# Expert weights split early, a ring of eight for the residuals, and query and key stacks in 8 transfers of 6 KB runs

## The chip, the core and the metric

One core of one Trainium2 chip runs the whole program. The metric is the device time of one execution in microseconds (us). The engines are TensorE (PE), VectorE (DVE), ScalarE (ACT), GpSimd (POOL) and SyncE (SP), which only issues transfers. Sixteen DMA engines carry all transfers: those that SyncE issues stand in queue q1, ScalarE's in q10, GpSimd's indirect ones in q0.

## What is computed

A small language-model tower over 64 x 128 token ids, 192 wide. Names are shortened.

```python
x = turns[ids]                                  # (64, 128, 8)
emb = einsum('bstp,tpd->bsd', x[..., None] ** arange(5), poly) + pos_table[:128]
h = (emb - mean) * rsqrt(var + 1e-12) * gamma + beta

q1, k1, v1 = qkv(layernorm(h), W_qkv1)          # 12 heads of 16
q2, k2, _  = qkv(layernorm(h), W_qkv2)
a = softmax(q1 @ k1.T / 4) - lam * softmax(q2 @ k2.T / 4)
o = (a @ v1).transpose(0, 2, 1, 3).reshape(B, N, 192)
h = h + rmsnorm(o) * norm_w @ W_proj + b_proj

t = layernorm(h)                                # 4 experts, one chosen per token
top = argmax(t @ Wg + bg)
y = gelu(t @ W1[e] + b1[e]) @ W2[e] + b2[e]     # e = 0..3, hidden 768
h = h + y[top]
```

## The kernel before, in words

The 64 rows of 128 tokens are worked off in 32 groups of two. Every float32 factor of the large products is split into a high and a low float16 part, and three products of the parts stand for one.

**The attention loop.** `over_steps` runs 41 steps, from FIRST = -4 to LAST = 36, each with twelve slots. All steps are written out. A plan for each engine (`PE_PLAN`, `ACT_PLAN`, `DVE_PLAN`, `POOL_PLAN`) names for each task its slot and its offset: a task with offset +2 works in step s on group s+2. So the steps -4 to -1 fill a pipeline, steps 0 to 31 are full or nearly so, and the last ones drain it. Each engine walks through its own list in this order and waits on semaphores; what stands behind a wait on its engine waits too.

**Queries and keys.** TensorE multiplies xT by wqkv into three PSUM banks (L722); ScalarE copies them to `qkh` as float16 (helper line L886, slots 10, 0 and 3), VectorE subtracts to get `qkl` (L1317, slots 11, 0 and 4). Both have 128 partitions, six tiles and 256 tokens; tiles 0 to 2 are the queries and 3 to 5 the keys. SyncE writes them to `qk_dram` (`to_dram`, L407: first four tiles, then two) and reads them back as stacks (`stack`, L412): `Qs` holds in partitions 0 to 47 of each half the high, high and low parts of the queries, `Ks` the high, low and high parts of the keys, so that one product over 48 rows is the whole split product. A ring of three holds them. Each group has 6 + 6 stack transfers of 96 KB, each into 16 partitions with 12 runs of 512 B in each. SyncE's order in a step is: negated maxima of the first block (`neg_max`), two spills, query stack, negated maxima of the second block, key stack.

**Scores twice.** In S (L785, lag of 6 slots) TensorE forms scores, VectorE takes maxima of 512 of them at a time (L1191, twelve in a step); the negated maxima are transposed to `nmT` and SyncE writes them as row 48 of `Qs` (L429, two transfers of 12 rows of 256 B for each block). In T (L798, lag of 18 slots) TensorE forms the transposed scores with that row; ScalarE exponentiates them (L945); products with the values follow (L825). T waits for the nmT transfers at its slots 6 and 0, S for the stacks at slot 6 (`ops_in`, L779).

**The residual.** GpSimd writes `hb`, the embedding plus the projection's bias (L604, slot 8, offset +3), for all 64 rows in one tensor. VectorE adds it in h1 (L1345, slot 9, offset -3).

**The expert weights.** In slot 4 of step 32 ScalarE issues the load of all four experts' weights (5.4 MB) into the part of `hb` that is read out by then. From step 33 on ScalarE copies high parts (L886) and VectorE subtracts low parts (L1147, L1151); the high and low parts of W2 lie in the memory of `Ks`. Two of the experts are subtracted after the table of tiles is made (L1410). The 14 small constants are issued by ScalarE in slot 4 of step -3, after the task powersT of slot 1.

**The experts.** GpSimd scatters each token's row to its expert's region in memory (`routed`); free places are padded. 35 tiles of 256 rows follow: load, transpose, product, gelu, product, indirect write to the output (L632).

## Time and profile before

| | |
|---|---|
| median of 3 runs | 967.27 us (964.12 to 969.87) |
| the profiled execution | 966.11 us |
| its span, first to last instruction | 964.4 us |
| mean granted TensorE clock | 0.948 |
| TensorE busy | 811.9 us (84%) |
| VectorE busy | 748.8 us (78%) |
| ScalarE busy | 629.9 us (65%) |
| GpSimd busy | 578.3 us (60%) |

Busy shares are means over stages with different limits. The table by stretches of time tells more: the ramp to about 110 us, the full loop to 600, the passage to 706, the expert tiles to the end. In it an engine that is busy for nearly the whole stretch sets the pace there. A transfer is busy in no engine's row: it shows in the queues' packets and as a wait of the instruction that needs it. Times of single instructions come from the order of time (the timeline).

### The profile page before, as it was taken

What the parts mean: (1) busy time and instruction counts of PE and PEld (TensorE: products, weight loads), DVE (VectorE), ACT (ScalarE), POOL (GpSimd) and SP (SyncE); (2) the same over time, 40 slices, a digit from 0 to 9 for tenths busy, and PEclk for the clock granted to TensorE, in tenths of its full rate; (3) what the DMA queues carried; (4) which work ended last, traced back from release to release, by engine and by line L of the source; (5) the groups of instructions that cost most, each with busy time, mean ns of one, the idle gap of its engine ahead of it and who ended that gap; (6) DMA issues with size and microseconds to landing.
All of it is one profiled execution on the core that took longest, in us unless ns stands there. A gap on an engine that the chain in (4) does not pass through costs nothing.

```text
span 964.4 us, 35148 instructions
## 1 busy us (share of the span) xinstructions
PE 811.9 (84%) x11931; PEld 635.0 (66%) x11932; DVE 748.8 (78%) x2085; ACT 629.9 (65%) x1409; POOL 578.3 (60%) x974
## 2 busy tenths in 40 slices
PE   1658899998999999999998999845179999999994
PEld 0446667776767777777776777633168787788884
DVE  1677899999999999999999999744556666666663
ACT  0336788888888888888888888756244444445451
POOL 7875777887787788788788775335502322323232
PEclk9968999999999999999999999886579999999998
DMA  3274556765665765665665665472232222323220
GB/s 82 63 123 103 116 102 142 145 119 133 147 127 125 141 140 121 147 139 124 132 140 113 143 150 129 101 194 91 111 98 82 92 85 77 99 75 97 80 80 6
DMA packets 157315, 108.82 MB, mean 113 GB/s; under 512 B 17652, under 2 KB 146790, under 8 KB 157174
## 3 DMA queue, kind: packets, MB, share of 16 engines
q1 hardware_dynamic: 141554, 79.94, 37.0%
q0 software_dynamic: 9504, 19.68, 7.5%
q10 hardware_dynamic: 6116, 7.36, 2.7%
q8 instruction: 84, 1.38, 0.7%
q14 instruction: 57, 0.47, 0.2%
HBM read 59.91 MB, written 47.20 MB: 111 GB/s over the span
## 4 chain that ended last, share of the span: by engine, by line
PE 47%; DVE 17%; issue 11%; DMA 8%; ACT 6%; POOL 6%; SPq 3%; ACTq 0%; DVEq 0%; POOLq 0%
PE s_bank L863 6%; PE t_bank L863 6%; PE misc L722 6%; DMA Qs_all<-nmT 6%; PE o_bank L875 6%; PE misc L875 6%; DVE nm L1191 5%; PE misc L678 3%; DVE qkl L1317 3%; PE o_bank L825 3%; PE misc L686 3%; PE s_bank L785 3%; PE misc L738 2%; PE t_bank L798 2%; DVE bst L1156 1%
## 5 line engine op out<-in xcount | busy, mean ns | idle before, releaser
L945 ACT ACTIVATE probs<-t_bank 128x512 f32<-128x512 f32 x384 | 227.8, 597 | 95.9 <-PE t_bank L798 90.9
L1191 DVE TENSOR_REDUCE nm<-s_bank 128x4 f16<-128x512 f32 x384 | 253.4, 677 | 30.4 <-PE s_bank L785 29.6
L632 POOL DMA_INDIRECT out_dram<-xn,tokens x70 | 72.8, 1041 | 187.3 <-DVE xn L1438 176.0
L722 PE MATMUL misc<-xT,wqkv 128*128 128x256 f16 x960 | 128.6, 284 | 22.0 <-DVE o L1292 15.5
L722 PEld LDWEIGHTS misc<-xT,wqkv 128*128 128x128 f16 x960 | 92.0, 101 | 45.4 <-DVE o L1292 18.1
L567 POOL DMA_INDIRECT routed<-row,slot_i x64 | 64.0, 1000 | 65.4 <-DVE slot_i L1310 53.1
L785 PE MATMUL s_bank<-Ks_all,Qs_all 48*128 48x128 f16 x1536 | 78.2, 222 | 20.7 <-DVE nm L1191 20.6
L798 PE MATMUL t_bank<-Qs_all,Ks_all 49*128 49x128 f16 x1536 | 76.8, 220 | 17.8 <-DMA Qs_all<-nmT 13.4
L1420 DVE CAST Qs_all<-probs 128x512 f16<-128x512 f32 x105 | 47.1, 449 | 49.2 <-ACT probs L1059 49.2
L886 ACT ACTIVATE xT<-misc 128x768 f16<-128x768 f16 x50 | 41.9, 838 | 66.4 <-PE misc L678 66.4
L785 PEld LDWEIGHTS s_bank<-Ks_all,Qs_all 48*128 48x128 f16 x1536 | 44.4, 95 | 54.0 <-DVE nm L1191 34.4
L738 PE MATMUL misc<-ident,ot 128*128 128x128 f32 x384 | 72.1, 298 | 6.8 <-ACT nmT L886 3.5
L1422 DVE TENSOR_TENSOR Qs_all<-probs,Qs_all 128x512 f16<-128x512 f32 x105 | 73.1, 696 | 3.6
L587 POOL DMA_INDIRECT turn<-in_L_tok_turns_dram,ids x64 | 65.7, 1026 | 17.1 <-issue 17.1
L1317 DVE TENSOR_TENSOR qkl<-misc,qkh 128x512 f16<-128x512 f32 x96 | 64.5, 672 | 7.2 <-ACT qkh L886 7.2
L886 ACT ACTIVATE oT<-misc 128x768 f16<-128x768 f16 x49 | 39.5, 807 | 43.7 <-PE misc L678 43.7
L886 ACT ACTIVATE qkh<-misc 128x512 f16<-128x512 f32 x96 | 56.6, 589 | 16.3 <-PE misc L722 16.3
L798 PEld LDWEIGHTS t_bank<-Qs_all,Ks_all 49*128 49x128 f16 x1536 | 51.3, 96 | 23.0 <-DMA Qs_all<-nmT 16.0
L886 ACT ACTIVATE ot<-o_bank 128x384 f32<-128x384 f32 x128 | 64.3, 502 | 1.4 <-PE o_bank L825 1.4
L738 PEld LDWEIGHTS misc<-ident,ot 128*128 128x128 f32 x384 | 40.8, 144 | 27.3 <-ACT nmT L886 9.3
L875 PE MATMUL o_bank<-Ks_all,Qs_all 128*128 x648 | 58.1, 247 | 0.0
L522 POOL TENSOR_TENSOR rs<-var,mhalf 128x6 f32<-128x6 f32 x41 | 55.8, 1361 | 3.4
(188 smaller groups left out, 1994.2 us busy)
## 6 DMA issues: line engine op xcount, KB each, us to landing
Qs_all<-qk_dram SPq DMA_DIRECT2D x192, 96.0 KB
Ks_all<-qk_dram SPq DMA_DIRECT2D x192, 96.0 KB
row<-routed SPq DMA_DIRECT2D x35, 400.0 KB, 3.2
qk_dram<-qkh SPq DMA_DIRECT2D x32, 256.0 KB
qk_dram<-qkl SPq DMA_DIRECT2D x32, 256.0 KB
qk_dram<-qkh SPq DMA_DIRECT2D x32, 128.0 KB, 1.9
qk_dram<-qkl SPq DMA_DIRECT2D x32, 128.0 KB, 2.2
hb<-in_L_ffn_W_dram ACTq DMA_DIRECT2D x1, 2304.0 KB, 22.2
```

The lines of the kernel that those rows point to most:

```text
L632: pool.indirect_dma_start(out=out.rearrange("b s d -> (b s) d"), out_offset=bass.IndirectOffsetOnAxis(ap=tokens[:, c, j:j + 1], axis=0), i ...
L722: mm = pe.matmul(m[:, half * GT:half * GT + GT], wqkv[:, r, part, t * P:t * P + P], xT[:, k, :], start=i == 0, stop=i == len(TERMS) - 1)
L738: mm = pe.transpose(m[:, c * P:c * P + P], ot[w % 2][:, c * P:c * P + P], ident[:, :])
L785: mm = pe.matmul(s_bank[a][:, i * P:i * P + P], Qs[at.par(off)][rows, p, n], Ks[at.par(off)][rows, p, n], start=True, stop=True)
L798: mm = pe.matmul(t_bank[a][:, i * P:i * P + P], Ks[at.par(off)][rows, p, n], Qs[at.par(off)][rows, p, n], start=True, stop=True)
L863: mm = pe.matmul(bank_[:, (t - 2 * k) * GT:(t - 2 * k + 1) * GT], w1f[:, bass.ds(at_w, P)], xe[at.par(0, 2)][:, ck, :], start=i == 0, stop ...
L875: mm = pe.matmul(y_bank[c][:, j * D:j * D + D], hid[:, c, x, k, j * P:j * P + P], w2f[:, bass.ds(e_down * (2 * HT * D) + (w * HT + k) * D, ...
L886: nc.scalar.activation(dst, src, ACT.Copy).then_inc(done, 1)
L945: nc.scalar.activation(probs[k % PROBS][:, :], t_bank[k % 2][:, :], ACT.Exp, scale=SCALE)\
L1191: V.tensor_reduce(nm[at.par(off)][:, b, k % 2, 4 * (cc // 2):4 * (cc // 2) + 4], s_bank[k % 2][:, :].rearrange("n (i m) -> n i m", i=4), A ...
L1317: V.tensor_tensor(qkl[:, 2 * t:2 * t + 2, :].rearrange("p t n -> p (t n)"), misc[BANK_OF[f"F{4 + t}"]][:, :], qkh[:, 2 * t:2 * t + 2, :].r ...
L1422: V.tensor_tensor(hid[:, c, 1, 2 * k:2 * k + 2, :], g, hid[:, c, 0, 2 * k:2 * k + 2, :], ALU.subtract).then_inc(S["hl_set"], 1)
```

## The change

Three things are changed together.

- The stacks. `qk_dram` gets the layout [3, part, side, 128, 3 x 256], so a spill writes 1,536 B per partition, three tiles at a time: queries first, keys second. The columns of wqkv are ordered so that one head's row number d stands on four neighbouring partitions i, and the twelve columns of a stack are three tiles for each of these. A stack row is then one run of 6,144 B. Where a half has two parts in the order high, low, both go in one transfer of 32 rows (source dimensions: part, d, run), the second high part in one of 16: two of each for the queries and two of each for the keys, 8 in all. T and S read the heads, and the maxima write, in the new order.
- `hb` becomes a ring of eight groups; GpSimd waits for h1 of the group that had the place.
- The expert weights have a staging tensor for one expert and tensors of their own. In slot 0 of step -4 ScalarE waits for the first loads, issues expert 0's load, the constants and one write of pads. In slot 7 of steps -3 to 0 ScalarE copies an expert's high parts, VectorE subtracts the low ones in slot 8, and in slot 11 of steps -3 to -1 ScalarE issues the next expert's load.

```diff
-STAGE = EXPERTS * 2 * HIDDEN + EXPERTS * HIDDEN // P * D
+KEEP = 8
...
+def kept(group):
+
+    return group % KEEP * GB
...
     a, b = k % 2, k // CH
-    return slice(64 * a, 64 * a + depth), 4 * (k % CH // 2) + i, slice(b * P, b * P + P)
+    return slice(64 * a, 64 * a + depth), 3 * i + k % CH // 2, slice(b * P, b * P + P)
...
-        hb = sb("hb", [P, NB, D], F32)
+        hb = sb("hb", [P, KEEP * GB, D], F32)
...
-        stage = hb[:, 0:STAGE // D, :].rearrange("p n d -> p (n d)")
...
+        stage = sb("stage", [P, 2 * HIDDEN + HT * D], F32)
+        stage1 = stage[:, 0:2 * HIDDEN].rearrange("p (r h) -> p r h", r=2)
+        stage2 = stage[:, 2 * HIDDEN:]
         w1f = sb("w1f", [P, EXPERTS * 4 * HIDDEN], F16)
-        w2f = Ks_all[:, :].rearrange("p c t n -> p (c t n)")
+        w2f = sb("w2f", [P, EXPERTS * 2 * HT * D], F16)
...
-        qk_dram = nc.dram_tensor("qk_dram", [3, 2, QK, GT], F16, kind="Internal").ap()
+        qk_dram = nc.dram_tensor("qk_dram", [3, 2, 2, P, 3 * GT], F16, kind="Internal").ap()
...
-            return cols.rearrange("p (q a i d) -> p q a i d", a=2, i=4, d=HD)[:, :, a]
+            return cols.rearrange("p (q a i d) -> p q a d i", a=2, i=4, d=HD)[:, :, a]
...
-            return cols.rearrange("p (q i a d) -> p q i a d", a=2, i=4, d=HD)[:, :, :, a]
+            return cols.rearrange("p (q a d i) -> p q a d i", a=2, i=4, d=HD)[:, :, a]
...
-                    to_dram(c, 0, 4, S["scr_w1"])
+                    to_dram(c, 0, S["scr_w1"])
                     apart(sp, S["qkh_set"], v_qk)
                     apart(sp, S["qkl_set"], v_qk)
-                    to_dram(c, 4, 6, S["scr_w2"])
+                    to_dram(c, 1, S["scr_w2"])
...
-                    stack(c, 0, (0, 0, 1))
+                    stack(c, 0)
                 neg_max(at, 1, v_nm[1])
                 if at.active(1):
-                    apart(sp, S["scr_w1"], v_scr)
                     apart(sp, S["scr_w2"], v_scr)
-                    stack(c, 1, (0, 1, 0))
+                    stack(c, 1)
...
-                    sp.dma_start(qk_dram[c, part].rearrange("(t p) n -> p t n", p=P)[:, t0:t1], t[:, t0:t1, :])\
+                    sp.dma_start(qk_dram[c, part, side], t[:, 3 * side:3 * side + 3, :].rearrange("p t n -> p (t n)"))\
                         .then_inc(done, 16)
...
-            def stack(c, side, parts):
+            def stack(c, side):
+
+                into = (Qs, Ks)[side][c].rearrange("p t n -> p (t n)")
+                both_at, high_at = ((0, 2 * HD), (HD, 0))[side]
                 for a in range(2):
-                    for r, part in enumerate(parts):
-                        rows = slice(64 * a + HD * r, 64 * a + HD * r + HD)
-                        src = qk_dram[c, part, side * 2 * D:(side + 1) * 2 * D].rearrange(
-                            "(p a d) n -> a d p n", a=2, d=HD)[a]
-                        dst = (Qs[c] if side == 0 else Ks[c])[rows, :, :]
-                        sp.dma_start(dst, src)\
-                            .then_inc(ops_in[c], 16)
+                    both = qk_dram[c, :, side].rearrange("h (a d i) m -> a h d (i m)", a=2, d=HD)[a]
+                    sp.dma_start(into[64 * a + both_at:64 * a + both_at + 2 * HD, :], both).then_inc(ops_in[c], 16)
+                    sp.dma_start(into[64 * a + high_at:64 * a + high_at + HD, :], both[0]).then_inc(ops_in[c], 16)
...
-                    pool.tensor_tensor(hb[:, bass.ds(at.val(off, GB, 0), GB), :], h0[:, :, :], mid(bproj[:, :], GB),
+                    ge(pool, S["h1_set"], upto(at.const + off - KEEP + 1, GB))
+                    pool.tensor_tensor(hb[:, kept(at.const + off):kept(at.const + off) + GB, :], h0[:, :, :], mid(bproj[:, :], GB),
...
-                            ge(pe, ops_in[at.par(off)], at.turned(off, 12 * 16))
+                            ge(pe, ops_in[at.par(off)], at.turned(off, 8 * 16))
...
+            def load_expert(e):
+
+                act.wait_ge(S["ffn_set"], 2 * e)
+                nc.scalar.dma_start(stage1[:, 0, :], w1[e, 0:P, :]).then_inc(S["ffn_in"], 16)
                 for r in (0, TAIL):
...
+                    nc.scalar.dma_start(stage1[r:r + TAIL, 1, :], w1[e, P:D, :]).then_inc(S["ffn_in"], 16)
+                nc.scalar.dma_start(stage2.rearrange("p (k d) -> p k d", d=D), w2[e].rearrange("(k p) d -> p k d", p=P))\
+                    .then_inc(S["ffn_in"], 16)
+
+            def expert_high(e):
+
+                act.wait_ge(S["ffn_in"], 64 * (e + 1))
+                copy(w1s[:, e, :, 0, :], stage1[:, :, :], S["w1h_set"])
+                copy(w2s[:, e, 0, :], stage2, S["w2h_set"])
...
-                    if at.it is None and (at.const, slot) == (FIRST + 1, 4):
+                    if (at.const, slot) == (FIRST, 0):
+                        act.wait_ge(S["emb_in"], 5 * 16)
+                        act.wait_ge(S["w_in"], 6 * 16)
+                        load_expert(0)
                         load_constants()
-                    if at.it is None and (at.const, slot) == (NG, 4):
-                        load_expert_weights()
-                    expert_weights(at, slot)
+                        act.wait_ge(S["small_set"], 5)
+                        nc.scalar.dma_start(routed[EXPERTS * CAP:ROWS].rearrange("(p j) w -> p j w", j=2), row[3][:, :, :])\
+                            .then_inc(S["pads_out"], 16)
+                    if slot == 7 and FIRST + 1 <= at.const < FIRST + 1 + EXPERTS:
+                        expert_high(at.const - FIRST - 1)
+                    if slot == SLOTS - 1 and FIRST + 1 <= at.const < FIRST + EXPERTS:
+                        load_expert(at.const - FIRST)
...
+            def expert_low(e):
+
+                dve.wait_ge(S["w1h_set"], e + 1)
+                V.tensor_tensor(w1s[:, e, :, 1, :], stage1[:, :, :], w1s[:, e, :, 0, :], ALU.subtract)\
+                    .then_inc(S["ffn_set"], 1)
+                dve.wait_ge(S["w2h_set"], e + 1)
+                V.tensor_tensor(w2s[:, e, 1, :], stage2, w2s[:, e, 0, :], ALU.subtract).then_inc(S["ffn_set"], 1)
...
+                    if slot == 8 and FIRST + 1 <= at.const < FIRST + 1 + EXPERTS:
+                        expert_low(at.const - FIRST - 1)
...
-                    V.tensor_reduce(nm[at.par(off)][:, b, k % 2, 4 * (cc // 2):4 * (cc // 2) + 4],
+                    V.tensor_reduce(nm[at.par(off)][:, b, k % 2].rearrange("n (i q) -> n i q", q=3)[:, :, cc // 2],
...
-                            in1=hb[:, bass.ds(at.val(off, GB, b), 1), :].rearrange("n o d -> n (o d)"),
+                            in1=hb[:, kept(at.const + off) + b, :],
...
-            expert_weights(4, 5, 6, 7)
             dve.wait_ge(S["table_set"], 2)
```

## Rows read from the trace of the kernel before

**Rows 1.** Busy time by stretch: stretch, us, each engine's busy us, clock, DMA share, GB/s

```profile
48.00:72.00 24.00, 14.32 (x109) 9.49 (x107) 17.33 (x52) 7.25 (x15) 17.26 (x33) 0.70 0.72 120
72.00:96.00 24.00, 20.58 (x296) 15.20 (x295) 16.93 (x38) 15.26 (x34) 12.10 (x22) 0.80 0.50 105
...
110.00:600.00 490.00, 452.66 (x7878) 350.35 (x7877) 465.72 (x1403) 415.44 (x965) 384.38 (x677) 1.00 0.61 133
636.00:706.00 70.00, 24.80 (x316) 17.91 (x316) 31.80 (x103) 31.36 (x52) 29.37 (x40) 0.61 0.48 146
```

**Rows 2.** Timeline of SyncE, query stacks of groups 0 and 31: start us, us

```profile
42.54 3.37 SPq L420 DMA_DIRECT2D Qs_all<-qk_dram  x6
...
605.25 2.73 SPq L420 DMA_DIRECT2D Qs_all<-qk_dram  x6
```

**Rows 3.** The page's queues (packets, MB, share) and issues (KB each, us to landing)

```profile
q1 hardware_dynamic: 141554, 79.94, 37.0%
...
qk_dram<-qkh SPq DMA_DIRECT2D x32, 128.0 KB, 1.9
```

**Rows 4.** Waits, whole span, then 600 to 706 us: us in total, times, longest

```profile
PE t_bank L798 <- DMA Qs_all<-nmT: 13.4, 9, 7.1
...
PE t_bank L798 <- DMA Qs_all<-nmT: 8.1, 3, 7.1
```

**Rows 5.** Queues and issues from 640 to 665 us

```profile
q1 hardware_dynamic: 48, 0.01, 0.2%
...
Qs_all<-nmT SPq DMA_DIRECT2D x2, 3.0 KB
```

**Rows 6.** Queues from 300 to 400 us (two rows) and 750 to 850 us (one)

```profile
q1 hardware_dynamic: 22451, 10.58, 51.2%
q0 software_dynamic: 1088, 2.50, 10.6%
...
q1 hardware_dynamic: 2076, 5.88, 19.3%
```

**Rows 7.** All DMA engines together, 636 to 646 us in 40 slices, GB/s

```profile
GB/s 137 287 246 295 393 332 332 356 369 418 406 381 356 344 319 406 393 406 356 283 270 253 230 170 219 230 308 330 330 335 285 302 232 295 357 404 383 258 258 209
```

**Rows 8.** Ramp: timeline of SyncE and ScalarE, and the landing of wst loads

```profile
7.10 0.61 SPq L374 DMA_DIRECT2D wst<-in_L_attn_W_qkv_dram  x1
...
wst<-in_L_attn_W_qkv_dram SPq DMA_DIRECT2D x2, 96.0 KB, 5.2
...
14.48 0.38 ACT L886 ACTIVATE powersT<-misc 40x256 f32<-40x256 f32 x1 [12.41 <-PE misc L702]
...
21.99 0.36 ACTq L904 DMA_DIRECT2D b_sb<-in_L_ffn_b_dram  x1
```

**Rows 9.** Timeline of ScalarE at the end of the expert loads' issues

```profile
636.25 0.65 ACTq L919 DMA_DIRECT2D hb<-in_L_ffn_W_dram  x1
637.00 1.08 ACT L945 ACTIVATE probs<-t_bank 128x512 f32<-128x512 f32 x2 [2.70 <-issue]
```

**Rows 10.** Groups of instructions by shape: busy us, mean ns of one, idle before

```profile
L1147 DVE TENSOR_TENSOR w1f<-hb,w1f 128x1536 f16<-128x1536 f32 x4 | 7.1, 1764 | 0.0
L886 ACT ACTIVATE w1f<-hb 128x1536 f16<-128x1536 f32 x4 | 5.9, 1475 | 0.0
L1151 DVE TENSOR_TENSOR Ks_all<-hb,Ks_all 128x1152 f16<-128x1152 f32 x4 | 5.8, 1461 | 0.0
...
L886 ACT ACTIVATE Ks_all<-hb 128x1152 f16<-128x1152 f32 x4 | 4.6, 1153 | 0.0
```

**Rows 11.** The group of GpSimd's 128x256 subtraction, and one of it in time

```profile
L532 POOL TENSOR_TENSOR os<-oo,os 128x256 f16<-128x256 f32 x32 | 23.0, 719 | 0.0
...
669.57 2.18 POOL L532 TENSOR_TENSOR os<-oo,os 128x256 f16<-128x256 f32 x1
```

**Rows 12.** Passage: a piece of the chain of waits, and VectorE's last subtraction

```profile
643.88 7.99 DMA Qs_all<-nmT
...
701.03 1.34 DVE L1151 TENSOR_TENSOR Ks_all<-hb,Ks_all 128x1152 f16<-128x1152 f32 x1
```

More of the change, by code:

```diff
@@ L286, in build @@
         pad_at = sb("pad_at", [1, EXPERTS], I32)
[L289 to L292 removed]
+        stage = sb("stage", [P, 2 * HIDDEN + HT * D], F32)
+        stage1 = stage[:, 0:2 * HIDDEN].rearrange("p (r h) -> p r h", r=2)
+        stage2 = stage[:, 2 * HIDDEN:]
         w1f = sb("w1f", [P, EXPERTS * 4 * HIDDEN], F16)
[L294 removed]
+        w2f = sb("w2f", [P, EXPERTS * 2 * HT * D], F16)
         w1s = w1f[:, :].rearrange("p (e r x h) -> p e r x h", e=EXPERTS, r=2, x=2)
[L296 removed]
+        w2s = w2f[:, :].rearrange("p (e x n) -> p e x n", e=EXPERTS, x=2)
         hid = Qs_all[:, :].rearrange("p c t n -> p (c t n)")[:, 0:4 * HT * GT].rearrange("p (c x k n) -> p c x k n", c=2, x=2, k=HT)
@@ L906, in load_constants @@
                 assert n == CONSTS
-            def load_expert_weights():
-                act.wait_ge(S["h1_set"], STAGE // D)
-                act.wait_ge(S["small_set"], 5)
-                nc.scalar.dma_start(routed[EXPERTS * CAP:ROWS].rearrange("(p j) w -> p j w", j=2), row[3][:, :, :])\
-                    .then_inc(S["pads_out"], 16)
-                nc.scalar.dma_start(stage1[:, :, 0, :], w1[:, 0:P, :].rearrange("e p h -> p e h")).then_inc(S["ffn_in"], 16)
-                for r in (0, TAIL):
-                    nc.scalar.dma_start(stage1[r:r + TAIL, :, 1, :], w1[:, P:D, :].rearrange("e p h -> p e h"))\
-                        .then_inc(S["ffn_in"], 16)
-                nc.scalar.dma_start(stage2.rearrange("p e (k d) -> p e k d", d=D),
-                             w2.rearrange("e (k p) d -> p e k d", p=P)).then_inc(S["ffn_in"], 16)
@@ L922, in expert_weights @@
-            def expert_weights(at, slot):
-                e = {(NG + 1, 8): 0, (NG + 2, 5): 1, (NG + 2, 7): 2, (NG + 2, 9): 3}.get((at.const, slot))
-                if at.it is None and e is not None:
-                    act.wait_ge(S["ffn_in"], 64)
-                    act.wait_ge(S["t_ready"], NCH * NG)
-                    copy(w1s[:, e, :, 0, :], stage1[:, e], S["w1h_set"])
-                    copy(w2s[:, e, 0, :], stage2[:, e], S["w2h_set"])
-                if at.it is None and at.const == LAST and slot == SLOTS - 1:
-                    nc.scalar.activation(sq[0:1, 0, 0:1], sumsq[0:1, 0:1], ACT.Gelu).then_inc(S["w2h_set"], 1)
+            def load_expert(e):
+                act.wait_ge(S["ffn_set"], 2 * e)
+                nc.scalar.dma_start(stage1[:, 0, :], w1[e, 0:P, :]).then_inc(S["ffn_in"], 16)
+                for r in (0, TAIL):
+                    nc.scalar.dma_start(stage1[r:r + TAIL, 1, :], w1[e, P:D, :]).then_inc(S["ffn_in"], 16)
+                nc.scalar.dma_start(stage2.rearrange("p (k d) -> p k d", d=D), w2[e].rearrange("(k p) d -> p k d", p=P))\
+                    .then_inc(S["ffn_in"], 16)
@@ L941, in step @@
+                    if slot == SLOTS - 1 and FIRST + 1 <= at.const < FIRST + EXPERTS:
+                        load_expert(at.const - FIRST)
+                    if (at.const, slot) == (LAST, SLOTS - 1):
+                        nc.scalar.activation(sq[0:1, 0, 0:1], sumsq[0:1, 0:1], ACT.Gelu).then_inc(S["w2h_set"], 1)
                     off, k = chunk_of(slot, LAG_T)
@@ L1139, in prepare @@
                         .then_inc(S["setup_dve"], 1)
-            def expert_weights(*parts):
-                for part in parts:
-                    e = part // 2
-                    if part % 2 == 0:
-                        dve.wait_ge(S["w1h_set"], e + 1)
-                        V.tensor_tensor(w1s[:, e, :, 1, :], stage1[:, e], w1s[:, e, :, 0, :], ALU.subtract)\
-                            .then_inc(S["ffn_set"], 1)
-                    else:
-                        dve.wait_ge(S["w2h_set"], e + 1)
-                        V.tensor_tensor(w2s[:, e, 1, :], stage2[:, e], w2s[:, e, 0, :], ALU.subtract)\
-                            .then_inc(S["ffn_set"], 1)
+            def expert_low(e):
[4 more added lines that the diff above has]
+                V.tensor_tensor(w2s[:, e, 1, :], stage2, w2s[:, e, 0, :], ALU.subtract).then_inc(S["ffn_set"], 1)
             def stats(src, st, st_sem):
@@ L1175, in step @@
                     finish(at, slot)
+                    if slot == 8 and FIRST + 1 <= at.const < FIRST + 1 + EXPERTS:
+                        expert_low(at.const - FIRST - 1)
                     begin(at, slot + 1)
                     finish(at, slot + 1)
-                    if (at.const, slot) == (NG + 2, 4):
-                        expert_weights(0, 1)
-                    if (at.const, slot) == (NG + 3, 4):
-                        expert_weights(2, 3)
             def maxima(at, slot):
```

6 lines of the change are left out of this document (1 added, 5 removed).

## The prediction

> **What bounds the kernel now.** I read the table of windows first [rows 1]. From 110 to 600 us, where the attention loop is full, VectorE is busy 465.7 of 490 us (95%), TensorE 452.7 at a full clock, and the DMA engines 61%. VectorE sets the step there. The step is 18.15 us: SyncE issues the query stack of group 0 at 42.54 us and that of group 31 at 605.25 [rows 2], 562.7 us for 31 steps. The ramp (0 to 110 us) and the passage to the experts (636 to 706 us, VectorE busy 31.8 of 70) are chains of waits with every engine part idle [rows 1]; the expert tiles after 707 us are TensorE's.
>
> Second, the queues. Queue 1 (SyncE's) moved 141,554 packets [rows 3]; 12 x 192 packets of each group are the 512 B rows of the stacks. Third, waits: TensorE waited 13.4 us for the nmT transfers, which lie in the queue behind a stack, 8.1 of it after 600 us [rows 4]. So stacks cost the full loop about 5 us today, and their cover is large: the K stack of a group is issued ten slots before its first use.
>
> **Stacks: which engines carry a transfer.** The rows let me count. A transfer posts its data packets and one completion packet for each DMA engine that takes part. From 640 to 665 us queue 1 holds two nmT transfers of 12 rows each and nothing else, and it moved 48 packets [rows 5]: 24 rows and 24 completions, 12 per transfer, not 16. The total agrees. Each group has 12 stack transfers (192+16 packets), two of 512+16, two of 256+16 and four nmT of 12+12: 4,192, times 32 is 134,144. 37 loads and pad writes of 128+16 give 5,328, and the set-up, counted by its shapes, 2,082: 64+16 for x_in, 40+10 for poly_sb, four of 128+16, and the six loads of wst with two or three rows a partition (400, 272, twice 208, twice 144). The sum is 141,554, the row's number exactly; with 16 completions for each nmT it would be 512 more. So a transfer is cut by its outermost count (12 rows: 12 engines; 40: 10; 16, 64 or 128: 16).
>
> The new stack has four transfers per group whose source is [2 (high, low), 16, 3072]: its outermost count is 2, beside 32 partitions. The only cut that both sides allow is in two. No row shows a count below 10, so the ends are two engines and sixteen; I take two, since every transfer in the count followed its outermost number. (The Trainium skill, DMA: Bandwidth & Descriptors, section "Why a DMA increments its semaphore by 16 and not by 1", says the same: the largest number up to 16 that divides the slowest dimension of both sides, on the lowest-numbered engines. The 48 packets agree with it; no run here shows its case of two yet. By the same page's advice to coalesce alone, the change would be a gain: its time is that of the first rival.)
>
> **The price of that.** Per group each of the two engines gets 4 x 16 = 64 rows of 6,144 B, plus 4 rows of the four transfers that sixteen engines share: 68 rows. What does a 6 KB row take? Queue 1 took 51.2% of 1,600 engine-us for 22,451 packets of 471 B on average, 36.5 ns each, and 19.3% for 2,076 packets of 2,832 B, 149 ns each [rows 6]. The straight line (0.0476 ns per byte) gives 307 ns for 6,144 B and 87 ns for 1,536 B. The other end is the best slice of the weight load, 418 GB/s over sixteen engines, 26.1 GB/s for one [rows 7]: 235 ns. I take 250 ns, near the fast end, because two engines alone don't compete for memory as sixteen did in that slice. 68 x 0.25 = 17.0 us. Beside it in the same queue: the spill of qkh and qkl (32 rows of 1.5 KB per engine, 2.8 us), the indirect transfers of queue 0 (10.6% of a step, 1.9 us) [rows 6], and one gap: the query stack waits on scr_w1, whose transfers now lie behind the previous key stack, so the queue runs dry for an issue and a landing, 1.9 us as the 128 KB spill shows [rows 3]. Together 6.6 us. Step: 17.0 + 6.6 = 23.6 us, against 18.15. Over 31 steps that is +169 us. Ends: 235 ns gives 22.6 us (+138), 307 ns 27.5 us (+290); without the gap and with queue 0 beside the stacks it could be 3.8 us less (+51).
>
> (The Trainium skill, SBUF — State Buffer, section "Door 1: The DMA port swizzle", measured 27.6 GB/s where one port is written. By it a row takes 223 ns, the step is 21.8 us and the whole 1,091 us.)
>
> VectorE's cover of 18 us is thus gone; who waits is TensorE at the nmT waits of slots 0 and 6 and at the stack wait of slot 6, then ScalarE (probs) and VectorE (maxima). SyncE issues 8 instead of 12 transfers, 1.8 us less at 0.46 each (six took 2.73), on a queue that waits for others between them [rows 2]: nothing. The maxima write nm with a stride of three, the same elements by the same count: nothing.
>
> **Ring of eight for hb.** GpSimd waits in slot 8 for h1 of group s-5, which VectorE finished two steps before: nothing, where ends could be two extra sequencer instructions, under 0.1 us a step on an engine that is busy 384 of 490 us [rows 1].
>
> **Set-up.** ScalarE now waits in step -4 for the last wst load: issued at 7.10, landing about 5.2 us later, 12.3 us [rows 8]. Then it issues four expert loads (2.6 us, one as long as the 0.65 at 636.25 [rows 9]), the 14 constants (14.48 to 22.35, 7.9 us [rows 8]) and the pads (0.4): to 23.2 us. Behind them on ScalarE stands powersT of step -3, now at 14.48 us [rows 8]. TensorE's F2, VectorE's statistics and GpSimd's R1 and H0 wait for it: +8.7 us, with no cover. Then for each expert 2.6 us of ScalarE copies (1.475 and 1.153) and 3.2 us of VectorE subtractions (1.764 and 1.461) [rows 10] in a chain that has little slack. GpSimd's 128x256 subtraction took 2.18 us beside such a VectorE subtraction where its mean is 0.72 [rows 11], so H0 stretches too. Experts 0 and 1 fall before the first stack: +3 us each (0 to 8). ScalarE's wait for an expert's load (1.35 MB, some 8 us) holds xT and qkh behind it; in steps -1 and 0 this lies under the longer step, but 84 KB per engine of each load go through the same two engines: 4.4 us at 19 GB/s, +8.7 for two.
>
> **Passage to the experts.** Gone there: the wait for the nmT transfers of 643.88, 7.99 us beside the weight load [rows 12] (about 2 without it, as a small spill lands): -6; ScalarE's issues, with 2.70 us idle ahead of the exponential at 637.00 [rows 9]: -2.7; one copy of each kind on the chain [rows 10]: -2.6; two stretched GpSimd subtractions, 1.5 and about 2 [rows 11]: -3.5. The four VectorE subtractions after the table end at 702.4 us [rows 12], while the first rows of a tile were issued at 701.2 and take 4 to 5 us: nothing. Sum -15, of which I count -14 (ends -8 and -17): something late always stands next, here the routed writes. The last groups' nmT still lie behind two-engine stacks: +3.
>
> **Sum.** The profiled execution took 966.1 us (span 964.4 and 1.7 around), 1.2 under the median of 967.3. 966.1 + 169 + 8.7 + 6 + 8.7 - 14 + 3 = 1,147.5 us.
>
> **Rivals.** (a) All sixteen engines carry the wide transfers after all. Then the queue has 12 rows per engine and step instead of 68, nmT no longer waits behind stacks (-5 in the loop), the ramp costs 8.7 + 6 + 3 and the passage gives 14: 965 us, 945 to 985 by the ends of those terms. It decides if the cut goes by the 32 partitions. For it: all wide transfers seen so far used sixteen. Against it: the 12 of nmT, whose other side is one partition. This one ends at no change, and on its faster side.
> (b) Two engines, and TensorE's clock falls. In the ramp, after waits, the granted clock was 0.70 and then 0.80, where the full loop had 1.00 [rows 1]. Its work of a step is 16.8 us at the full clock (452.7 / 27 steps); at a granted 0.75 that is 22.4 us, which no longer fits beside the waits. I put the step at 26.5 us, +90: 1,237 us. It decides once the waits for nmT and the stacks are long enough to take the clock down. Against it: they come in several short pieces a step.
> (c) Two engines, each row at the line's 307 ns: 1,268 us. It is the upper end of the forecast's own term.
>
> **How the numbers follow.** Forecast 0.65, (b) 0.20, (a) 0.12, other 0.03. The forecast's own range is 1,030 to 1,270 by the ends above, most of it between 1,060 and 1,270; with (b) the range is 1,060 to 1,290 and leaves out (a) and the tails, about 2 in 10. A measurement of this kernel tells some 0.5% (5 us) from no change: slower 0.90, same 0.06, faster 0.04, all of the latter two from (a).
>
> **What would show it.** Queue 1 should have 37,362 packets if the wide transfers post 2 completions, 39,154 if 16 (29,952 or 31,744 of the groups and 7,410 of the rest). The share of the sixteen engines should fall although the queue is never empty; nmT waits should lead TensorE's list with hundreds of us; powersT should start near 23 us; query stacks should be 23.6 us apart; no copies of w1f should stand after 640 us. I am wrong if stacks are 18 us apart, if rows of 6 KB are cut into smaller packets that spread, or if the step grows without waits for nmT or the stacks.

## The result, and the profile after

The changed kernel took 1150.85 us (median; 1149.04 to 1154.27), the kernel before on the same chip 966.31 (964.12 to 969.87): ratio 1.191, 95% interval 1.188 to 1.196. The forecast was 1147.5 us. Its profiled execution has a span of 1149.4 us, against 964.4.

The page of the changed kernel, busy time (us, share, instructions), the two queues (packets, MB, share of 16 engines) and the chain's share by engine:

```profile
PE 877.9 (76%) x11931; PEld 672.2 (58%) x11932; DVE 746.8 (65%) x2085; ACT 634.3 (55%) x1409; POOL 585.0 (51%) x974
...
q1 hardware_dynamic: 37362, 79.93, 20.8%
q0 software_dynamic: 9504, 19.68, 5.2%
...
PE 46%; DMA 24%; ACT 8%; issue 8%; DVE 5%; SPq 3%; POOL 3%; ACTq 1%; DVEq 0%; POOLq 0%
```

VectorE is as busy as before in all (748.8 us then), so it only waits longer. Queue 1 moves the same 79.9 MB as in [rows 3] with a quarter of the packets and a little over half the share (20.8% against 37.0%), and still the kernel is slower. A mean share over sixteen engines does not tell that two of them carry most of it.

The table by stretches, the full loop; it answers to [rows 1]:

```profile
110.00:600.00 490.00, 388.43 (x5889) 289.73 (x5889) 345.21 (x1037) 313.26 (x721) 295.89 (x523) 0.86 0.29 99
```

No engine is busy for as much as 80% of it, the DMA engines for 29% on average. A stage in which none of these is full is a chain of waits, for each other or for something without a row of its own, as two of the DMA engines. TensorE's own longest sum of waits from 110 to 800 us is this one (us in total, times, longest); it answers to [rows 4], where this wait cost 13.4 us in the whole span:

```profile
PE t_bank L800 <- DMA Qs_all<-nmT: 123.1, 29, 5.0
```

SyncE's timeline gives the step. First issues of the query stacks of groups 0 and 31 (they answer to [rows 2]), then one step of its list:

```profile
56.48 0.73 SPq L421 DMA_DIRECT2D Qs_all<-qk_dram  x1
...
802.02 0.67 SPq L421 DMA_DIRECT2D Qs_all<-qk_dram  x1
```

```profile
319.18 0.67 SPq L421 DMA_DIRECT2D Qs_all<-qk_dram  x1
...
323.58 1.59 SPq L430 DMA_DIRECT2D Qs_all<-nmT  x2
325.21 0.66 SPq L421 DMA_DIRECT2D Ks_all<-qk_dram  x1
...
336.43 1.57 SPq L430 DMA_DIRECT2D Qs_all<-nmT  x2
...
344.03 0.67 SPq L421 DMA_DIRECT2D Qs_all<-qk_dram  x1
```

The 31 steps take 745.5 us, 24.05 each (18.15 before). The profile's chain of waits for one step:

```profile
323.44 0.12 ACT nmT L888
323.58 0.81 SPq L430
324.43 8.53 DMA Qs_all<-nmT
333.01 0.61 PE t_bank L800 x8
...
338.42 1.57 PE misc L724 x10
...
342.38 0.69 DVE qkl L1311
...
348.43 0.81 SPq L430
349.28 7.76 DMA Qs_all<-nmT
```

The second block's nmT is issued 4.4 us after the query stack, stands behind its rows on the two engines, and lands at 333.0, 13.8 us after that stack's first issue. TensorE goes on at once, and 11.1 us later its products, the subtraction and the spill have led to the next query stack (344.03). So this step, 24.85 us, is 13.8 + 11.1. The profile's chain itself does not run through the query stack: after the subtraction it goes over TensorE and ScalarE to the next nmT's issue (348.43), since the profile knows only that this transfer was under way, not what it stood behind. That its 7 to 9 us (7.0 to 8.6 from 150 to 650 us) come from the query rows ahead of it is what e5 and e10 test.

| span, us | before | after | difference | forecast |
|---|---|---|---|---|
| to the query stack of group 0 | 42.5 | 56.5 | +13.9 | +14.7 |
| 31 steps | 562.7 | 745.5 | +182.8 | +177.7 |
| stack of group 31 to the first row load | 95.9 | 83.1 | -12.8 | -11 |
| expert tiles | 263.3 | 264.2 | +1.0 | 0 |

### The profile page after: what moved, and what is told of

Its sections match the earlier page's. It is cut to its first block, busy times and chain, and to the rows that moved or that the text cites. A ratio compares the mean times of both kernels' runs of the same rounds, so it can differ in the third digit from the quotient of the medians.

```text
span 1149.4 us, 35020 instructions
## 1 busy us (share of the span) xinstructions
PE 877.9 (76%) x11931; PEld 672.2 (58%) x11932; DVE 746.8 (65%) x2085; ACT 634.3 (55%) x1409; POOL 585.0 (51%) x974
## 3 DMA queue, kind: packets, MB, share of 16 engines
q1 hardware_dynamic: 37362, 79.93, 20.8%
## 4 chain that ended last, share of the span: by engine, by line
PE 46%; DMA 24%; ACT 8%; issue 8%; DVE 5%; SPq 3%; POOL 3%; ACTq 1%; DVEq 0%; POOLq 0%
DMA Qs_all<-nmT 21%; PE s_bank L865 5%; PE t_bank L865 5%; PE misc L877 5%; PE o_bank L877 5%; PE misc L724 4%; PE misc L740 4%; PE o_bank L827 4%; PE s_bank L787 3%; PE t_bank L800 3%; PE misc L680 3%; PE misc L688 3%; SPq L430 2%; ACT xT L888 2%; DVE qkl L1311 2%
## 5 line engine op out<-in xcount | busy, mean ns | idle before, releaser
L800 PE MATMUL t_bank<-Qs_all,Ks_all 49*128 49x128 f16 x1536 | 86.7, 240 | 130.8 <-DMA Qs_all<-nmT 129.1
L724 PE MATMUL misc<-xT,wqkv 128*128 128x256 f16 x960 | 142.4, 304 | 22.8 <-DVE o L1286 12.6
L800 PEld LDWEIGHTS t_bank<-Qs_all,Ks_all 49*128 49x128 f16 x1536 | 58.5, 106 | 137.5 <-DMA Qs_all<-nmT 134.5
L724 PEld LDWEIGHTS misc<-xT,wqkv 128*128 128x128 f16 x960 | 99.2, 109 | 52.5 <-DVE o L1286 15.3
L787 PE MATMUL s_bank<-Ks_all,Qs_all 48*128 48x128 f16 x1536 | 84.0, 235 | 23.2 <-DVE nm L1185 14.1
L740 PE MATMUL misc<-ident,ot 128*128 128x128 f32 x384 | 87.2, 347 | 1.5 <-DVE o L1277 0.8
L787 PEld LDWEIGHTS s_bank<-Ks_all,Qs_all 48*128 48x128 f16 x1536 | 47.7, 100 | 60.4 <-issue 23.8
L588 POOL DMA_INDIRECT turn<-in_L_tok_turns_dram,ids x64 | 65.6, 1025 | 17.1 <-issue 17.1
L888 ACT ACTIVATE qkh<-misc 128x512 f16<-128x512 f32 x96 | 56.9, 593 | 29.7 <-PE misc L724 26.9
L827 PE MATMUL o_bank<-probs,Vl 128*17 128x128 f32 x1536 | 71.4, 333 | 0.3 <-issue 0.3
L740 PEld LDWEIGHTS misc<-ident,ot 128*128 128x128 f32 x384 | 49.1, 168 | 21.7 <-issue 13.1
L877 PE MATMUL o_bank<-w2f,Qs_all 128*128 x648 | 57.8, 247 | 0.0
```

What stands on the lines that cost most here:

```text
L724: mm = pe.matmul(m[:, half * GT:half * GT + GT], wqkv[:, r, part, t * P:t * P + P], xT[:, k, :], start=i == 0, stop=i == len(TERMS) - 1)
L740: mm = pe.transpose(m[:, c * P:c * P + P], ot[w % 2][:, c * P:c * P + P], ident[:, :])
L787: mm = pe.matmul(s_bank[a][:, i * P:i * P + P], Qs[at.par(off)][rows, p, n], Ks[at.par(off)][rows, p, n], start=True, stop=True)
L800: mm = pe.matmul(t_bank[a][:, i * P:i * P + P], Ks[at.par(off)][rows, p, n], Qs[at.par(off)][rows, p, n], start=True, stop=True)
L827: mm = pe.matmul(o_bank[32 * j:32 * j + HD + 1, (k % 3) * P:(k % 3) * P + P], (Vx if w % 2 == 0 else Vl)[c][:, b, head, :], probs[k % PROB ...
L877: mm = pe.matmul(y_bank[c][:, j * D:j * D + D], hid[:, c, x, k, j * P:j * P + P], w2f[:, bass.ds(e_down * (2 * HT * D) + (w * HT + k) * D, ...
```

## The experiments

"Group 0" is the start of its query stack, the step is the mean of the 31 that follow, the passage runs from group 31's query stack to the first row load; all from SyncE's timeline of each run. The kernels e5, e6 and e9 to e11 were executed once each, e3 twice (1199.28 and 1215.66 us; its rows are those of the second), e1, e2, e4, e7 and e8 three to ten times. Executions of one kernel lie up to 16 us apart, so a few us between two spans mean little.

| kernel | group 0 | step | passage | span |
|---|---|---|---|---|
| before | 42.5 | 18.15 | 95.9 | 964.4 |
| after | 56.5 | 24.05 | 83.1 | 1149.4 |
| e1, sixteen engines | 57.1 | 18.14 | 76.8 | 960.5 |
| e2, queries on sixteen | 56.4 | 18.52 | 81.0 | 975.9 |
| e3, keys on sixteen | 57.7 | 26.05 | 84.4 | 1213.7 |
| e4, experts and ring alone | 55.5 | 18.41 | 76.8 | 967.3 |
| e5, half of the queries on sixteen | 56.9 | 20.02 | 80.7 | 1022.1 |
| e6, e3 with the keys held back | 56.3 | 23.08 | 82.7 | 1118.8 |
| e7, e1 with late constants | 51.0 | 18.11 | 78.8 | 954.2 |
| e8, stacks on sixteen alone | 44.2 | 17.97 | 93.9 | 959.6 |
| e9, nmT ahead of the queries | 56.8 | 28.70 | 84.5 | 1296.0 |
| e10, nmT by ScalarE | 56.3 | 22.35 | 88.6 | 1101.9 |
| e11, stacks on two alone | 43.5 | 23.88 | 99.7 | 1147.9 |

**e1: the same bytes and runs, on sixteen engines.** The wide transfer gets the row number d (16) as its outermost dimension, the part inside it. For the keys the high part is read twice by the wide transfer, and the low part comes by the narrow one.

```diff
-                    both = qk_dram[c, :, side].rearrange("h (a d i) m -> a h d (i m)", a=2, d=HD)[a]
...
+                    high, low = (qk_dram[c, h, side].rearrange("(a d i) m -> a d (i m)", a=2, d=HD)[a] for h in range(2))
+                    if side == 0:
+                        wide = qk_dram[c, :, side].rearrange("h (a d i) m -> a d h (i m)", a=2, d=HD)[a]
+                    else:
+                        wide = high.unsqueeze(1).broadcast_to([HD, 2, 4 * 3 * GT])
...
```

> Edit: the eight stack transfers stay, but the wide one of 32 rows walks its source as [16 (d), 2, 3072]: the queries' high and low rows interleaved, the keys' high rows twice, the narrow one being high queries against low keys. Same bytes, same number of transfers, same products. Theory (the cut goes by the outermost count, 2 in the changed kernel): sixteen completions for each transfer, so 39,154 packets in queue 1, query stacks 18.1 us apart again, time 950 to 985 us. Rival (the slowness is in 6 KB runs or in 32 rows being written by one transfer, whatever the order): stacks stay 24 us apart and the time near 1,150 us.

Measured 962.44 us (960.17 to 965.58) against 965.63, ratio 0.9968 (0.9948 to 0.9988). Queue 1 on its page:

```profile
q1 hardware_dynamic: 39154, 79.94, 28.7%
```

That is 1,792 packets more than the changed kernel, 14 more completions for each of 128 wide transfers. 6 KB runs, the expert part and the ring are all still in it; the number of engines differs (and with it the order of the rows within a stack), and 189 us of span go.

**e2 and e3: one side at a time.** The wide transfers of one side are cut into their two parts of 16 rows, which sixteen engines carry; the other side stays wide on two.

```diff
-                    sp.dma_start(into[64 * a + both_at:64 * a + both_at + 2 * HD, :], both).then_inc(ops_in[c], 16)
+                    if side in (1,):
+                        for h in range(2):
+                            at_ = 64 * a + both_at + HD * h
+                            sp.dma_start(into[at_:at_ + HD, :], both[h]).then_inc(ops_in[c], 16)
+                    else:
+                        sp.dma_start(into[64 * a + both_at:64 * a + both_at + 2 * HD, :], both).then_inc(ops_in[c], 16)
```

(e3; e2 has `side in (0,)`.)

> Edit: only the queries' wide transfer is cut into two of 16 rows (10 transfers a group); the keys keep theirs with outermost count 2. Both theories see the two engines with 40 rows a step instead of 68. Theory A (the step is a chain: the second block's nmT transfers stand behind the query stack and slot 0 of TensorE waits for them): that wait goes, the keys drain while slots 9 to 5 run, step about 18.2 us, 960 to 990 us. Theory B (the two engines' load sets the step): 40 x 0.24 + 6.6 = 16.2 us, hidden under VectorE's 18.1, the same 960 to 990 us. It is the pair of the next run. Packets: 38,258 to 38,300.

> Edit: only the keys' wide transfer is cut into two of 16 rows; the queries keep theirs with outermost count 2. The load of the two engines is the same as in the run before, 40 rows a step. Theory A (chain through nmT behind the query stack): the wait of 8.1 us and more from issue to slot 0 stays where about 4.7 us are free, so the step is 21 to 22.5 us and the time 1,050 to 1,100 us. Theory B (load of the two engines): hidden, 960 to 990 us.

e2 took 973.45 us, ratio 1.009 (1.0055 to 1.0124); e3 1207.47 us, ratio 1.250 (1.239 to 1.261). Both take the same number of rows, 28 a step, off each of the two engines. With the queries off them the two-engine keys cost 0.4 us a step (18.52 against 18.14); with the keys off, nothing is gained, and the kernel is slower than with both on two engines. So the load of the two engines, by which I had summed the step, does not alone set it: the place of the rows counts. (Both have 39,282 packets in queue 1, not the number that I had worked out for e2: 64 more transfers bring 16 completions each, and the 64 that are cut had 2. That was an error of arithmetic.) What slowed e3 was open; its nmT of the same step took 10.30 us where the changed kernel's took 8.53:

```profile
323.46 10.30 DMA Qs_all<-nmT
```

**e4: experts and ring alone**, with the stacks of before.

> Edit: the changed kernel with the stacks of the kernel before (512 B runs, 12 transfers), so the experts' early load and the ring of eight alone. Prediction's terms: +8.7 (powersT behind ScalarE's issues, measured as 9.9 in the changed kernel) and +6 before the first stack, about +3 for experts 2 and 3, -14 in the passage: 965 to 975 us, no change or up to 1 per cent slower. Rival (the early split is free, the passage gain stands): 950 to 955 us. Rival (the ramp pays more): above 980.

968.56 us (965.86 to 975.55), ratio 1.003 (1.0005 to 1.0055): group 0 starts 13.0 us later, the passage is 19.1 us shorter, the loop 7.9 us longer, of which 5.3 in the first three steps.

**e5: a dose.** Only the queries' wide transfer of the second half is cut; the edit is that of e2 with another condition.

```diff
...
+                    if side == 0 and a == 1:
...
```

> The changed kernel, but of the two wide query transfers the one of the second half is cut into its two parts of 16 rows each; the keys keep their wide transfers. Each of the two engines then has 16 + 4 query rows ahead of the second block's nmT instead of 32 + 2, and 52 or so stack rows a step instead of 66. Theory P (the place in the queue: only rows that stand between the query stack's start and that nmT cost anything): 14 rows x 0.25 us = 3.5 us less, the nmT wait falls from 5.0 to about 1.5 us a step, the step from 24.03 to 20.5, the span from 1149.4 to about 1040 (1025 to 1060). Theory S (the wait is no matter of rows but comes whenever any wide query transfer is there, for instance by its completion on two engines): the step stays at 23 to 24 us and the span above 1115.

1024.06 us, span 1022.1: theory P. The chain (first row) and the full loop by stretches:

```profile
322.36 5.57 DMA Qs_all<-nmT
```

```profile
110.00:600.00 490.00, 432.40 (x7229) 329.39 (x7223) 424.42 (x1275) 381.90 (x886) 357.97 (x630) 0.96 0.37 121
```

14 query rows fewer ahead of the nmT make it land 3.0 us sooner and the step 4.03 us shorter, where 3.5 was expected; the span is just under the 1025 to 1060 named there. From the query stack (317.62) to the landing it is 10.3 us, 3.5 less than in the changed kernel, and from there to the next query stack 9.8, against 11.1. The second part shrank too, with the granted clock of TensorE at 0.96 in place of 0.86.

**e6: what slowed e3.** SyncE issues the key stack of e3 only after the second block's nmT has landed.

```diff
                     apart(sp, S["scr_w2"], v_scr)
+                    if at.active(-1):
+                        ge(sp, nm_in[1][at.par(-1)], at.turned(-1, 32))
                     stack(c, 1)
```

> The kernel with the keys in 16-row transfers, but SyncE issues the key stack only when the second block's nmT has landed, so that the sixteen engines' key rows no longer run beside the two engines' query rows. Theory C (those key rows slow the query rows of the two engines; that made the nmT take 10.3 instead of 8.5 us and the step 25.2 instead of 24.0 us): the nmT is back at 8.0 to 8.6 us, the step at 23.5 to 24.0 us or below, the span at 1130 to 1155. Theory T (the keys' six transfers cost something else, as longer issues or more work in each engine's ring): the step stays at 25 us and the span at 1200 or more, and the later key stack can only add to it.

1120.76 us, span 1118.8: adding a wait to e3 took 95 us off its span of 1213.7 (87 off its median). (The step of 25.2 us named there for e3 was read one group short; over 31 steps it is 26.05.) From 150 to 650 us the nmT in the chain land after 6.2 to 7.8 us, in e3 after 9.5 to 11.1. Two of them in e6:

```profile
311.77 7.77 DMA Qs_all<-nmT
...
335.80 7.10 DMA Qs_all<-nmT
```

The queue's rows show what the two engines' rows lose. Queue 1 in e3 from 323 to 324 us, query rows alone, and from 330 to 331 us, at the end of the key rows:

```profile
q1 hardware_dynamic: 8, 0.05, 11.8%
...
q1 hardware_dynamic: 10, 0.02, 15.9%
```

In the first, two engines start eight rows of 6 KB in a microsecond, 236 ns each. In the second the whole queue starts 0.02 MB, at most four such rows, though the two engines have query rows to do until the nmT lands at 333.76.

The mean of a longer stretch says less. Queue 1 in e3 from 325 to 333 us, keys beside queries; in e6 from 320 to 326 us and from 343 to 349 us, keys without queries:

```profile
q1 hardware_dynamic: 220, 0.73, 46.9%
...
q1 hardware_dynamic: 240, 0.60, 36.3%
...
q1 hardware_dynamic: 247, 0.61, 57.3%
```

46.9% of 128 engine-us for 220 packets is 273 ns a packet, but the other two are 145 and 223 ns: rows of keys slow each other as well, and not alike in every step.

Theory C holds, and by more than it said: the nmT land after 7.1 to 7.8 us in the two rows above (8.0 to 8.6 expected), the step is 23.08 and the span under 1130. Transfers in e3 that nobody needed soon thus slowed the rows that the nmT waited for.

(The Trainium skill, SBUF — State Buffer, section "Door 1: The DMA port swizzle", has partitions 0 to 15 of each half on four ports, shared with 32 to 47. Keys and queries of a half would then meet at the same few ports. In e6 the keys moved 0.6 MB in those 6 us, about 100 GB/s for sixteen engines where the best slice of [rows 7] has 418, which is in line with it, though their issues alone take 4 of the 6 us; no run here separates the port from the memory behind it.)

**e7 and e8: what the parts are worth on sixteen engines.** e7 is e1 with the loads of the constants and the pads back in slot 4 of step -3.

```diff
                         load_expert(0)
+                    if (at.const, slot) == (FIRST + 1, 4):
                         load_constants()
```

> The sixteen-engine form of the change (962.4 us, span 960.5), with the loads of the 14 constants and the write of pads back in slot 4 of step -3, behind powersT; only expert 0's load stays in step -4. Theory A (the issues ahead of powersT stand on the ramp's chain for their whole length): 8 to 9.5 us of issues leave it, powersT starts at about 16 us instead of 24.5, the query stack of group 0 is issued at about 48 us instead of 57, and the span is 951 to 953, the time 953 to 955. Theory B (the ramp's chain has another late link beside it, the loads or the expert's copies): powersT starts earlier but the query stack of group 0 does not, and the time stays at 960 to 963.

955.98 us (954.81 to 957.29) against 965.74, ratio 0.9885 (0.9864 to 0.9906): the fastest kernel here, 1.15% under the one before, though above the 953 to 955 us of theory A. powersT starts 8.1 us sooner than in e1 (24.54):

```profile
15.11 1.28 ACT L891 ACT_TABLE_LOAD   x1 [14.98 <-issue]
...
16.40 0.38 ACT L891 ACTIVATE powersT<-misc 40x256 f32<-40x256 f32 x1
...
51.04 0.63 SPq L424 DMA_DIRECT2D Qs_all<-qk_dram  x1
```

Of the 8.1 us 6.0 arrive at group 0's query stack (51.04 against 57.08). Most of those issues do stand on the ramp's chain, but not with their whole length; what takes up the other 2 us is open.

e8 has the kernel before's experts and ring, with e1's stacks.

> The kernel before with the stacks alone changed: 8 transfers of 6,144 B runs, in the form that sixteen engines carry; experts and residuals as before. Theory A (the parts add up: experts alone +2.9 of span, both together -3.9): span 957 to 959, about 6.5 us less than before, time ratio 0.993; the saving should be in the nmT wait of the passage and in a step a little under 18.15 us. Theory B (VectorE sets the loop, and the passage's nmT wait goes in either way): no difference, 963 to 967 us.

959.58 us (956.75 to 961.3), ratio 0.9915 (0.9892 to 0.9938), the step 17.97 instead of 18.15. The stack part on sixteen engines is thus a gain of its own, 0.6 to 1.1%. Longer runs, fewer transfers and the new spills come together in it, and no run separates them. The gain is in the loop (5.8 us over 31 steps). The saving that theory A saw in the passage is only 2.0 us: the nmT wait stays, here from 600 to 706 us:

```profile
PE t_bank L798 <- DMA Qs_all<-nmT: 6.3, 1, 6.3
```

**e9: the order in SyncE's list.**

```diff
-                    apart(sp, S["scr_w1"], v_scr)
-                    stack(c, 0)
                 neg_max(at, 1, v_nm[1])
                 if at.active(1):
+                    apart(sp, S["scr_w1"], v_scr)
+                    stack(c, 0)
                     apart(sp, S["scr_w2"], v_scr)
                     stack(c, 1)
```

> The changed kernel with one place exchanged in SyncE's list: the second block's negated maxima go out ahead of the query stack, not behind it; all stacks stay on two engines, 68 rows a step on each. Then only the first block's nmT stand behind stack rows: issued some 8 us after the queries, behind the last 9 us or so of the 16.5 us of stack rows, and needed six slots (8 to 9 us) after their issue, so nearly hidden. Theory P (only rows that stand ahead of a needed nmT cost): step 18.5 to 21 us, span 980 to 1060, TensorE's wait for the nmT under 60 us in all. Theory L (the load on the two engines sets the step, as the prediction's sum had it: 17.0 us of stack rows, 2.8 of spill and 1.9 of queue 0): step 21.8 to 23.6 us, span 1080 to 1140, the waits are then for the stacks themselves.

1297.97 us, outside both. The nmT waits are gone, and another has taken their place (waits from 110 to 700 us; two pieces of SyncE's timeline; two of the chain; TensorE's timeline):

```profile
PE s_bank L787 <- DMA Ks_all<-qk_dram: 185.3, 20, 10.9
...
310.75 1.52 SPq L430 DMA_DIRECT2D Qs_all<-nmT  x2
312.32 0.65 SPq L421 DMA_DIRECT2D Qs_all<-qk_dram  x1
...
316.43 16.30 DMA Ks_all<-qk_dram
332.72 0.05 issue
...
332.77 0.61 PE L787 MATMUL s_bank<-Ks_all,Qs_all 48*128 48x128 f16 x8 [9.48 <-DMA Ks_all<-qk_dram]
```

Both stacks now start at 312.32 and the keys are in at 332.73, 20.4 us later; S needs them at slot 6 of the next step, and from there it takes 8.9 us to the next stacks (341.63). Neither theory had this wait. Two things feed it. The 68 rows start 1.6 us behind the issue of the second block's nmT, where in the changed kernel the query stack starts 4.4 us ahead of it: 6 us later in the step. And in a step of 18.15 us the ten slots between are some 15 us, while here TensorE comes to that slot 11.0 us after the stacks start (it waits 9.5 us, to 332.77). That the slots run faster because VectorE no longer holds them back is likely, but no run shows it. Place matters, as theory P has it, but P knew only one of two loops.

**e10: the nmT in a queue of their own.** ScalarE issues them behind the copy that makes them.

```diff
-                neg_max(at, 0, v_nm[0])
...
-                neg_max(at, 1, v_nm[1])
...
                             copy(nmT[:, cols], misc[BANK_OF[f"NM{b}"]][:, ASIDE:].bitcast(F16)[0:VH, 0:P], S["nmT_set"])
+                            ge(act, S["nmT_set"], at.val(off, 2, b + 1))
+                            for a in range(2):
+                                nc.scalar.dma_start(Qs[at.par(off)][64 * a + 48:64 * a + 49, :, cols],
+                                                    nmT[PAIRS * a:PAIRS * a + PAIRS, cols]).then_inc(nm_in[b][at.par(off)], 16)
```

> The changed kernel, but ScalarE issues the four nmT transfers of a step, in its own queue q10, right after the copy that makes each; they stand behind no stack row in a queue, though on the same engines. ScalarE gets four issues of 0.8 us, 3.2 us a step on top of the 15.4 it is busy in a step at 18.15. Theory P (the place in queue q1): the nmT land in 2 to 3 us, TensorE's waits for them go, and the step is 18.6 to 20.5 us, now set by ScalarE; span 985 to 1045. Theory E (what counts is the engine, whatever the queue: engines 0 and 1 finish the query rows first): the nmT still take 7 to 8 us and the step stays at 23 to 24 us. Theory L (load of the two engines): the nmT land early, but the step is 21.8 to 23.6 us.

1103.93 us, span 1101.9, the step 22.35 us: theory L by the step. TensorE's wait for the nmT falls from 123 to 35 us, and the chain alternates between three landings (SyncE's first query issue and last key group of that step, then the chain):

```profile
303.14 0.61 SPq L419 DMA_DIRECT2D Qs_all<-qk_dram  x1
...
307.64 0.46 SPq L420 DMA_DIRECT2D Ks_all<-qk_dram  x1
...
309.33 4.98 DMA Qs_all<-nmT
...
317.05 8.38 DMA qk_dram<-qkl
...
329.90 17.13 DMA Ks_all<-qk_dram
```

The nmT land after 5.0 us (314.31), not 7.0 to 8.6, though the two engines still have query and key rows to do: issued from 303.14 on, 68 rows of 0.24 us last to 319 us at least. The first spill (its low part issued at 317.05) stands behind the key rows of the step before for 8.4 us, and the query stack waits for it: the wait for scr_w1 that the prediction had as its gap. And the keys come in 21.5 us after the first query issue (325.51 to 347.03). With the nmT out of the way, the chain runs through the 68 rows on two engines; that they set the step is read from it and from theory L's range, not tested by a run of its own.

(The Trainium skill, DMA: Bandwidth & Descriptors, section "Queues, rings and completion order": each DMA engine takes turns between the queues' rings. The 4.98 us are in line with it; in strict order of issue this nmT would have landed behind the key rows too, after some 10 us, an estimate from the 319 us above.)

**e11: the stacks on two engines alone.**

> The kernel before with the stack part of the change alone, on two engines; experts and residuals as before. Theory A (the parts add up; experts alone gave +2.9 of span): span 1143 to 1150, step 23.9 to 24.1 us, the query stack of group 0 at 43 to 45 us, the passage longer than the 83 us of the changed kernel by 10 to 19. Theory B (the early experts and the two engines get in each other's way in the first steps): span under 1135.

1149.65 us, span 1147.9: theory A on span and step. It splits the account: the stacks cost 0.9 us up to group 0, 177.5 in the loop and 3.8 in the passage; the expert part on top of them 13.0, 5.4 and -16.5, in sum 1.8 (the spans differ by 1.5). Each of these is the difference of two executions.

## Why the prediction came out as it did, point by point

- **Two engines: right.** 37,362 packets, to the packet, and e1 turns it round. (The rule quoted there of the Trainium skill, that the largest number up to 16 that divides the slowest dimension of both sides is the number of engines, agrees: two completions for each of the 128 wide transfers.)
- **Price of a row, 0.25 us: right.** e5's 14 rows moved the stretch from query stack to landing by 3.5 us, 0.25 each, and queue 1 of the changed kernel has from 330 to 331 us eight packets, on 1.9 of the sixteen engines, 238 ns each:

```profile
q1 hardware_dynamic: 8, 0.05, 11.9%
```

- **The step, 17.0 + 6.6 = 23.6 us: near in number (e11: 23.88; after: 24.05), wrong in what it is made of.** The prediction summed the load of 68 rows. The step that the runs show is 13.8 us from the query stack to the second block's nmT, about 8.5 of it the 34 query rows, and 11.1 us of TensorE, VectorE and the spill. The key rows, the other half of the 17.0, are beside it: off the two engines they give back 1.0 us (e6, 23.08). The load is a second bound just under the first, 22.35 us in e10, and that the two lie so close is luck: nothing in the sum made the number right. Where they part, it fails: by load alone e3 would have been 960 to 990 us, and it took 1207. The forecast named the waits for nmT as the ones that lengthen the step; it should have taken the length from the loop through them.
- **The gap of 1.9 us for the spill behind the keys: wrong in size.** Where it is on the chain, it is 8.4 us (e10); in the changed kernel the chain has no such wait.
- **Rival (b), the clock: partly there.** The granted clock of the full loop fell to 0.86. TensorE's work per step is 388.43 / 490 x 24.05 = 19.1 us instead of 16.8. In e5, at 0.96, the 11.1 us are 9.8, so some 1.3 of the 5.9 us a step may be the clock between these two levels; what the rest up to 1.00 costs no run shows. The forecast's sum had no term for it: it is a part of the 11.1 us, not a case of its own.
- **Ramp: +13.9 against +14.7.** powersT started at 24.39, not 23.2. The 1.2 us more are a table load of ScalarE, at 0.79 us in the kernel before and now behind the issues. The ramp came out shorter all the same; in e7, 6.0 of 8.1 us at powersT reach the query stack. ScalarE's rows:

```profile
22.62 0.44 ACTq L933 DMA_DIRECT2D routed<-row  x1
23.09 1.28 ACT L888 ACT_TABLE_LOAD   x1 [22.96 <-issue]
24.39 0.38 ACT L888 ACTIVATE powersT<-misc 40x256 f32<-40x256 f32 x1
```

  GpSimd stretched beside the expert subtractions as foreseen. Its 384-element operations, 0.83 and 1.00 us on average in the kernel before:

```profile
29.56 1.63 POOL L597 TENSOR_TENSOR e<-e,rs 128x384 f32<-128x384 f32 x1
31.27 1.99 POOL L603 TENSOR_TENSOR h<-e,beta 128x384 f32<-128x384 f32 x1
```

- **Experts 2 and 3, +8.7: too much.** e11 against the changed kernel gives 5.4. Nor is the reason shown, that the loads go through the two engines: e4, whose stacks are on sixteen, pays 7.9 in the loop. The stacks' part of the loop was too small by 8.5 (177.5 against 169), so the two misses partly cancel, again luck.
- **Passage, -14 and +3: -16.5 and +3.8.** Signs and order right, both a little short.
- **The ring of eight and SyncE's fewer issues at nothing:** GpSimd has no wait for h1 in the changed kernel, and SyncE's share of the chain is 3% before and after. No run changed them alone.
- **Rival (a), 965 us:** it is e1, 962.4.

## What to carry to other kernels

Before merging transfers, write down the outermost dimension of both sides: merging them helped here only while that number still spread them over the engines (e8 against e11), and the count of packets (data and completions) shows how many took part. A small transfer that an engine waits for costs whatever was put into its queue ahead of it, so ask of every large transfer not how much it loads the engines but what stands behind it and how soon that is needed. When a kernel stops being bound by an engine, its covers counted in slots get shorter in microseconds: fixing one loop can uncover a longer one (e9: 11.0 us where some 15 had been counted on).

## What the runs showed of the hardware

- Two DMA engines moved 0.05 MB per us in 6,144 B rows, 8 rows a us, while queue 1 used no other (238 ns a row); eight transfers with long runs were slower than twelve with short ones.
- The rows of two engines are slowed by transfers that run on the others: at most four started in a microsecond in place of eight (e3), and a kernel became 7% faster (1207 to 1121 us) when a wait kept them apart.
- A 3 KB transfer in a second queue passed stack rows of the first on the same engines: 5.0 instead of 7.0 to 8.6 us (e10).
- Reordering two items in a list of transfers, with no byte more or less, cost 147 us (e9).
